# Splitting the residual addition of two layer norms between VectorE and GpSimd

### What is the reference?

```python
def _layernorm(x, eps=1e-5):
    m = mean(x, -1); v = mean((x - m) ** 2, -1)
    return (x - m) / sqrt(v + eps)

def attn(x):                       # no softmax: a holographic scan
    bound = circ_conv(x, bind_key)                 # over the 1024 features
    hologram = einsum('ts,bsd->btd', decay_matrix, bound)   # d ** (t - s), causal
    return x + gate * circ_corr(hologram, unbind_key)

def ffn(x):                        # HIDDEN = 3072, int32 weights times 1/127
    return (silu(x @ wg.T) * (x @ wu.T)) @ wd.T

x = x + _layernorm(attn(_layernorm(x)))            # x: 8 x 2048 x 1024 f32
x = x + _layernorm(ffn(_layernorm(x)))
```

### What was edited?

In stage 3 of both layer norms, features 0 to 511 of the residual addition stay on VectorE, and features 512 to 1023 are added by a new GpSimd instruction. Whoever waited for the addition now waits for both: the ScalarE copy that reuses the tile `T` two tiles later, the statistics of the second layer norm, the stage boundary, and the store.

```diff
@@ -409,7 +409,9 @@
 
     def lnacc_s1(PSRC, Tb, c, wait_pe, t_free_dv):
         w("scalar", "PE", wait_pe)
-        w("scalar", "DV", t_free_dv)
+        if t_free_dv:
+            w("scalar", "DV", t_free_dv[0])
+            w("scalar", "GP", t_free_dv[1])
         return op("scalar", lambda e: e.activation(
             Tb[:], PSRC[:], AF.Identity, bias=0.0, scale=1.0,
             accum_out=SCR[:, c:c + 1]), "SC")
@@ -442,8 +444,12 @@
             Tb[:], Tb[:], AF.Identity, bias=SCR[:, c + 5:c + 6], scale=SCR[:, c + 4:c + 5]), "SC")
         w("vector", "SC", sc_nrm)
         w("vector", "DV", x_war_dv)
-        dv_xadd = op("vector", lambda e: e.tensor_tensor(Xt[:], Xt[:], Tb[:], ALU.add), "DV")
-        return sc_nrm, dv_xadd
+        dv_xadd = op("vector", lambda e: e.tensor_tensor(
+            Xt[:, 0:512], Xt[:, 0:512], Tb[:, 0:512], ALU.add), "DV")
+        w("gpsimd", "SC", sc_nrm)
+        gp_xadd = op("gpsimd", lambda e: e.tensor_tensor(
+            Xt[:, 512:1024], Xt[:, 512:1024], Tb[:, 512:1024], ALU.add), "GP")
+        return sc_nrm, (dv_xadd, gp_xadd)
 
     pb.close()
     pc = ExitStack()
@@ -521,15 +527,18 @@
     prev_dn_sc = 0
     slot_pe = [0, 0]
     prev_half_sc = sc_cp[15]
-    prev_half_dv = dv_xattn[15]
+    prev_half_dv = dv_xattn[15][0]
 
     w("gpsimd", "PE", pe_retr[15])
-    w("gpsimd", "DV", dv_xattn[15])
+    w("gpsimd", "DV", dv_xattn[15][0])
+    w("gpsimd", "GP", dv_xattn[15][1])
     w("gpsimd", "SC", sc_cp[15])
     w("scalar", "PE", pe_retr[15])
-    w("scalar", "DV", dv_xattn[15])
+    w("scalar", "DV", dv_xattn[15][0])
+    w("scalar", "GP", dv_xattn[15][1])
     w("vector", "PE", pe_retr[15])
     w("vector", "SC", sc_cp[15])
+    w("vector", "GP", dv_xattn[15][1])
     dv_xfin = [0] * TN
 
     def emit_ln2(hf, war_dv):
@@ -538,7 +547,8 @@
         for tl in range(8):
             t = tg0 + tl
             p = 12 * (tl % 2)
-            w("vector", "DV", dv_xattn[t])
+            w("vector", "DV", dv_xattn[t][0])
+            w("vector", "GP", dv_xattn[t][1])
             if tl >= 2:
                 w("vector", "DV", agg_fin[tl - 2])
             op("vector", lambda e, t=t, p=p: e.bn_stats(STA[:, p:p + 6], X[t][:, 0:512]))
@@ -695,10 +705,11 @@
         def dn_stage3(tl):
             t = tg0 + tl
             pr = tl % 2
-            nrm, xadd = lnacc_s3(T1FA[pr], 6 * pr, X[t], sc_sqf[tl], dv_xattn[t])
+            nrm, xadd = lnacc_s3(T1FA[pr], 6 * pr, X[t], sc_sqf[tl], dv_xattn[t][0])
             dv_nrmf[tl] = nrm
             dv_xfin[t] = xadd
-            w("sync", "DV", dv_xfin[t])
+            w("sync", "DV", dv_xfin[t][0])
+            w("sync", "GP", dv_xfin[t][1])
             dma("sync", out[t, :, :], X[t][:], "ST")
 
         w("tensor", "WWD", wt_wd)
```

### What did one profiled run look like?

The page is one execution under the profiler, slowest core; times in us unless marked ns, Lnnn a source line. Parts: engine busy times, 40 slices in busy tenths (PEclk is TensorE's granted clock), DMA queues, the critical chain, the costliest instruction groups (busy, mean ns, idle before and its releaser), DMA issues.

```text
span 823.3 us, 8366 instructions; the slowest of 8 cores (811.9 to 823.3 us)
## 1 busy us (share of the span) xinstructions
PE 672.2 (82%) x2966; PEld 298.2 (36%) x3024; DVE 248.8 (30%) x595; ACT 208.3 (25%) x309; POOL 32.4 (4%) x64
## 2 busy tenths in 40 slices
PE   0465788998301799799999999598999999999993
PEld 0122322443101444244444444343444444444441
DVE  1444420355566225411122132233222211111333
ACT  2012322343433311322222122513222222213222
POOL 3000000000000000000000000000000000000000
PEclk9979655899855799899999999699999999999998
DMA  9989600000002044244444111013444444400111
GB/s 209 223 221 171 116 1 0 1 1 1 1 10 41 1 76 78 52 77 76 78 77 76 27 52 52 0 52 81 74 77 77 78 77 77 77 0 26 52 53 76
DMA packets 13145, 53.40 MB, mean 65 GB/s; under 512 B 1472, under 2 KB 1472, under 8 KB 12848
## 3 DMA queue, kind: packets, MB, share of 16 engines
q0 software_dynamic: 8496, 36.08, 25.6%
q1 hardware_dynamic: 4608, 16.78, 6.0%
HBM read 80.12 MB, written 8.39 MB: 107 GB/s over the span
## 4 chain that ended last, share of the span: by engine, by line
PE 71%; DVE 9%; issue 7%; DMA 6%; ACT 6%; POOL 1%; DVEq 0%; ACTq 0%; POOLq 0%
PE pg L637 19%; PE pu L645 19%; PE pu L714 10%; PE pf L714 10%; DMA cubb<-cuT 5%; PE pb L366 4%; PE cp L241 3%; ACT t1a L441 2%; DVE sqd L420 2%; PE pt L580 2%; ACT t1a L413 2%; PE pb L361 1%; DVE sta L545 1%; DVE x2t L584 1%; PE pr L483 1%
## 5 line engine op out<-in xcount | busy, mean ns | idle before, releaser
L637 PE MATMUL pg<-x2t,wgu 128*128 128x512 bf16 x752 | 176.6, 385 | 12.9 <-DVE xw L664 8.1
L645 PE MATMUL pu<-x2t,wgu 128*128 128x512 bf16 x752 | 172.4, 379 | 0.8
L658 ACT ACTIVATE sil<-pg,z 128x512 bf16<-128x512 f32 x96 | 65.5, 688 | 243.3 <-PE pg L637 243.2
L637 PEld LDWEIGHTS pg<-x2t,wgu 128*128 128x128 bf16 x768 | 75.4, 99 | 107.8 <-issue 22.0
L645 PEld LDWEIGHTS pu<-x2t,wgu 128*128 128x128 bf16 x768 | 75.1, 98 | 90.6
L664 DVE SCALAR_TENSOR_TENSOR xw<-sil,pu 128x512 bf16<-128x512 bf16 x64 | 43.7, 688 | 169.0 <-PE pu L645 166.9
L483 PE MATMUL pr<-hc,zt 128*128 128x512 bf16 x251 | 62.1, 389 | 8.0 <-ACT t1a L413 6.6
L241 PE MATMUL cp<-cubb,cbtb 128*128 128x512 bf16 x126 | 35.8, 450 | 37.8 <-DMA cubb<-cuT 35.4
L580 PE MATMUL pt<-idb_s,x2s 128*128 128x128 bf16 x128 | 15.8, 300 | 58.7 <-ACT x2s L570 45.5
L714 PE MATMUL pf<-wdtb,xw 128*128 128x512 bf16 x252 | 57.6, 379 | 2.3 <-DVE hc L664 2.1
L714 PE MATMUL pu<-wdtb,xw 128*128 128x512 bf16 x251 | 59.1, 388 | 0.4 <-issue 0.2
(11 more groups left out here) (91 smaller groups left out, 442.1 us busy)
## 6 DMA issues: line engine op xcount, KB each, us to landing
wgu<-wgu POOLq DMA_DIRECT2D x48, 512.0 KB, 5.1
x<-xin SPq DMA_DIRECT2D x16, 512.0 KB, 33.4
out<-x SPq DMA_DIRECT2D x16, 512.0 KB, 2.6
wdtb<-wdt POOLq DMA_DIRECT2D x1, 6144.0 KB, 40.6
cbtb<-cbt POOLq DMA_DIRECT2D x4, 512.0 KB, 25.8
cubb<-cuT POOLq DMA_DIRECT2D x4, 512.0 KB, 30.7
cstf_s<-cstf POOLq DMA_DIRECT2D x1, 257.0 KB, 7.8
cstb_s<-cstb POOLq DMA_DIRECT2D x1, 128.0 KB, 8.3
```

The costliest lines, as they stand in the source:

```text
L637: pe_g[eta][c] = op("tensor", lambda e, sl=sl, c=c, d=d: e.matmul(PG[sl][:, 512 * c:512 * c + 512], WGU[sl][:, 128 * d:128 * d + 128], X2T ...
L645: pe_u[eta][c] = op("tensor", lambda e, sl=sl, c=c, d=d: e.matmul(PU[sl][:, 512 * c:512 * c + 512], WGU[sl][:, 1024 + 128 * d:1024 + 128 * ...
L658: sc_sil[eta][c] = op("scalar", lambda e, sl=sl, c=c: e.activation(SIL[sl][:, 512 * c:512 * c + 512], PG[sl][:, 512 * c:512 * c + 512], AF ...
```

### What were the times without the change?

| | us |
|---|---|
| time, median of 2 runs | 826.52 (824.46 to 828.59) |
| profiled execution | 824.87 |
| its span, slowest core (core 0) | 823.3 |
| spans of the 8 cores | 811.9 to 823.3 |
| PE busy on core 0 | 672.2 (82%) |
| DVE busy | 248.8 (30%) |
| ACT busy | 208.3 (25%) |
| POOL busy | 32.4 (4%) |

### Did it help?

Change in run time: +3.1%.

| | before | after |
|---|---|---|
| time, median (us) | 825.08 | 850.66 |
| lowest time (us) | 820.63 | 847.92 |
| ratio, 95% interval | | 1.0306 (1.0277 to 1.0335) |
| profiled execution: spans of the cores (us) | 811.9 to 823.3 | 837.4 to 851.8 |

The change makes the kernel 25.6 us slower. The first two rows are from 10 executions of the kernel before and 11 of the kernel after.

The account below looks back on a forecast made before the run. Two places were to decide: the attention norms, where TensorE waits on VectorE and ScalarE, and the passage between feed-forward halves. 826.5 plus 12.5 plus 11 gave about 850 us, slightly less for overlap with waits: 848 us, range 828 to 856.

Parts of the forecast that it names:

- two losses: Late weight loads between the feed-forward halves, 12.5 us, and VectorE and GpSimd taking turns in the attention norms, 11 us.
- The term: Passage between feed-forward halves: weight loads issued after GpSimd's additions, at 566.8, land 5.1 us later; TensorE starts 12.5 us late.
- in turns: Attention norms: each tile costs 1.22 us more for GpSimd, 0.53 less for VectorE; plus 11 us over 16 tiles; chance 0.55.
- the undisturbed case: Attention norms: GpSimd works beside VectorE undisturbed, saving 0.53 us on each of 16 tiles, 8.5 us; kernel about 831 us.
- the sum: Attention norms, per tile: 1.22 us more for GpSimd's addition and 0.53 less for VectorE's, plus 0.69 us, over 16 tiles.
- The end of the kernel: At the end of the kernel the halves of the addition were to cancel, at no cost.
- attention term: Attention norms: VectorE and GpSimd taking turns add 0.69 us per tile, 11 us over 16 tiles; chance 0.55.
- load term: Start of the second feed-forward half: weight loads behind GpSimd's additions make TensorE start about 12.5 us late.

### Why was the prediction right?

It forecast 848 us from two losses, and 850.7 us came, for mostly the reasons given; two of its terms were too small and one too large.

**Main cause 1, the weight loads: 13.4 us.** The prediction said that the second half's first weight loads would stand in GpSimd's list behind the first half's additions and delay TensorE by 12.5 us. They did: TensorE's idle time in front of the second half rose from 1.6 to 17.4 us on the slowest core, and with the two loads alone put back ahead of the additions the kernel took 837.2 us in place of 850.7, with an idle time of 1.7 us. The term was mis-sized. The idle time grew by 15.8 us, not 12.5. Of the 3.3 us too little, 2.1 are the load itself: it took 7.2 us from issue to landing, with a second load and the store of a tile issued within 0.8 us of it, where the prediction took the median of 5.1. The rest is mostly that the additions ahead of it had grown longer (VectorE's half 1.78 us) instead of shorter. The restart at a lower clock (mean 0.64 of full speed over 5.3 us) cost 1.9 us more. That the run with the loads put back gained 13.4 and not 17.7 us is in part a remainder of the same fault: its third load still stood behind the additions and cost TensorE 1.3 to 1.8 us on four of the eight cores. What else is missing is no more than the spread of that run's executions (830.3 to 839.1 us).

**Main cause 2, taking turns in the attention norms: 6.4 us.** The prediction left open whether GpSimd's half runs beside VectorE's work for nothing (8.5 us less) or in turns (11 us more), and gave the second 0.55. It was turns. With the addition split in the attention norms alone the kernel took 831.0 us, against 825.1 before (ratio 1.0078, that is 6.4 us, 4.8 to 8.0). VectorE's half addition fell from 1.22 to 0.69 us, but the squares behind it rose from 1.22 to 2.23 us, since they wait until GpSimd has ended and then need 1.08 us. That GpSimd's reads are what shuts the other out was tested three ways: with a GpSimd that only writes, even across the squares, these take 1.22 us and the kernel 817 us, so the undisturbed case of the prediction, a gain of 8 us or so, is real; with a GpSimd that copies, reading one operand, the squares take 1.57 us and end 1.08 us after it; and with GpSimd started first, the squares fall to 1.21 us and VectorE's half addition rises to 1.78 us. The Trainium skill ("SBUF — State Buffer", "Who interferes with whom") says that a VectorE instruction with two SBUF inputs contends with a GpSimd one that reads SBUF, not with one that only writes, and ("SBUF — State Buffer", "Summary: rules for kernel authors") that the second to issue is blocked until the first finishes; both agree with these runs. Its condition of two SBUF inputs on VectorE's side was not tested: in every run the half addition and the squares have two, and no long VectorE instruction with one stood beside a reading GpSimd. The 11 us were too much: the sum put 0.69 us more on each of 16 steps, and the traces show 0.48 us on each of 15, because it laid the three instructions end to end. In the trace the addition and the squares together grow from 2.43 (180.33 to 182.76 before) to 2.90 us (185.24 to 188.14 after): VectorE's half takes 0.69, GpSimd ends 1.13 us behind it and the squares 1.08 us behind that, where the sum had 1.22 for each of the last two. The end of the stage adds 0.9 us, because the statistics wait for GpSimd's last half. Together that is 8.3 us of this stretch, of which the whole kernel shows the 6.4.

**The end of the kernel does not cancel: 3.1 us.** The prediction held that the halves cost nothing at the end. From the last copy out of PSUM to the end of the span the core took 15.3 us in place of 12.3, and 15.3 again with the weight loads put back ahead of the additions, but 12.2 with the feed-forward additions left whole on VectorE. In the feed-forward norms GpSimd starts 0.02 us ahead of VectorE, and VectorE's half then takes 1.78 us where the whole took 1.23; two such additions stand behind the last copy, which is 1.1 us. The other 2.0 us lie behind the last store, where SyncE waits 1.9 to 2.0 us for TensorE's queue to end its program and did 0.2 before. With the feed-forward additions left whole it is 0.2 again, so the wait came with their split; by what way no run took apart, and it stays open.

So the parts are 13.4 us for the two loads, 6.4 for the attention norms and 3.1 for the end, 23 of the 25.6 us that were measured. The runs bound the rest from the other side: from the attention split alone (831.0 us) to the kernel with the loads put back (837.2) are 6.2 us, which the feed-forward additions cost apart from the two loads. The end and the third load account for most of it; some 1.5 us are not explained and are within the spread of the runs. That the forecast came within 3 us is in part luck: its attention term of 11 us was too large by 4 to 5, its load term was too small, and the end, put at nothing, cost 3.

### What carries over to other kernels?

Moving work to an idle engine is priced by two things that its own duration does not show: what stands behind it in that engine's list of instructions (here two weight loads, worth 13.4 us, which could be put ahead of it), and what the other engine must wait for while it reads the same memory. Instructions that shut each other out gained nothing here from being split between VectorE and GpSimd: the 1024-column addition and the squares took 2.43 us on VectorE alone and 2.90 us shared. When an instruction that a change does not touch doubles in duration, compare its end with the end of whatever runs beside it: a distance that stays the same while the neighbour's length changes (1.08 us here, behind an addition and behind a copy) speaks for a wait inside the instruction, not for a slower one.

### What did the runs show of the hardware?

- The wait for the other engine is booked as duration, not as idle time: the squares' row says 2.23 us with no wait, VectorE's half addition 1.78 us. Busy time of VectorE rose from 248.8 to 263.7 us in the profiles though it had less to do.
- Who pays was settled here by 0.02 to 0.04 us between the two starts. One extra wait, long satisfied, on VectorE exchanged the order of the two starts and moved 1.0 to 1.1 us from the squares to the half addition.
- GpSimd's addition of 128x512 f32 takes 1.26 us when it is first, VectorE's 0.69. GpSimd writes the same area in 0.52 us.
- The weight loads landed in 5.1 us in the median, but in 7.2 us (5.8 to 7.3 on the eight cores) when issued with a second one and a store within 0.8 us, the second one in 9.1 to 10.6. Which of the neighbours costs how much no run took apart.
